# A stencil, an attention and two feed-forwards on one core: shared tiles, loads ahead of the barrier, looser stencil ends, and output halves between transposes

**Profiler page.** The page is one execution under the profiler, slowest core; times in us unless marked ns, Lnnn a source line. Parts: engine busy times, 40 slices in busy tenths (PEclk is TensorE's granted clock), DMA queues, the critical chain, the costliest instruction groups (busy, mean ns, idle before and its releaser), DMA issues. The chain is left out here.

```text
span 2797.5 us, 46255 instructions
## 1 busy us (share of the span) xinstructions
PE 2644.8 (95%) x17088; PEld 2035.9 (73%) x17088; DVE 1697.4 (61%) x3339; ACT 1024.7 (37%) x2160; POOL 1024.0 (37%) x761
## 2 busy tenths in 40 slices
PE   6984999999999999969999999999999999999997
PEld 2433777777777777657888888888787877877775
DVE  8974777777777777756444444445554564565543
ACT  1113666666666666611111111111223232322222
POOL 1004777777777777533100110012222322222210
PEclk9996999999999999989999999999999999999998
DMA  4324554646546455431011011104333343243311
GB/s 152 124 79 149 174 184 148 188 145 185 183 151 187 146 183 166 137 119 56 28 30 31 2 29 31 31 1 126 109 102 108 107 132 124 88 128 123 104 45 38
DMA packets 212632, 305.99 MB, mean 109 GB/s; under 512 B 14266, under 2 KB 93178, under 8 KB 209722
## 3 DMA queue, kind: packets, MB, share of 16 engines
q1 hardware_dynamic: 210682, 299.88, 34.1%
q0 software_dynamic: 1728, 3.16, 0.5%
HBM read 268.94 MB, written 34.05 MB: 108 GB/s over the span
## 5 line engine op out<-in xcount | busy, mean ns | idle before, releaser
L780 POOL TENSOR_TENSOR at_bias<-at_bias,at_mask 128x1024 f32<-128x1024 f32 x224 | 480.1, 2147 | 249.6 <-DMA at_bias<-in_fside_Bx16xSxS 248.3
L1145 DVE CUSTOM_DVE_ANT_0 at_bias<-at_bias,at_bank_score 128x512 f32<-128x512 f32 x512 | 338.1, 681 | 183.4 <-PE at_bank_score L1011 135.9
L96 PE MATMUL ff_bank_out<-ff_WH,ff_gH 128*128 128x512 f32 x1024 | 406.9, 397 | 1.9 <-DVE ff_gL L1903 1.9
L96 PE MATMUL ff_bank_hid<-ff_hH,ff_WH 128*128 128x512 f32 x1024 | 402.2, 393 | 2.8 <-DVE ff_WL L1856 2.8
L1633 ACT ACTIVATE ff_g<-ff_bank_hid,ff_b1c 128x512 f32<-128x512 f32 x256 | 175.5, 685 | 613.9 <-PE ff_bank_hid L98 613.9
L98 PE MATMUL ff_bank_out<-ff_WH,ff_gL 128*128 128x512 f32 x1024 | 400.3, 391 | 0.0
L97 PE MATMUL ff_bank_out<-ff_WL,ff_gH 128*128 128x512 f32 x1024 | 400.0, 391 | 0.0
L97 PE MATMUL ff_bank_hid<-ff_hL,ff_WH 128*128 128x512 f32 x1024 | 399.8, 390 | 0.0
L98 PE MATMUL ff_bank_hid<-ff_hH,ff_WL 128*128 128x512 f32 x1024 | 399.6, 390 | 0.0
L1903 DVE TENSOR_TENSOR ff_gL<-ff_g,ff_gH 128x512 fp32r<-128x512 f32 x256 | 179.9, 703 | 348.3 <-ACT ff_g L1633 343.8
L1532 POOL TENSOR_SCALAR ff_WH<-ff_stage 128x1024 fp32r<-128x1024 f32 x144 | 176.0, 1222 | 582.0 <-PE ff_bank_out L98 365.0
(11 more groups left out here) (305 smaller groups left out, 4285.9 us busy)
## 6 DMA issues: line engine op xcount, KB each, us to landing
at_bias<-in_fside_Bx16xSxS SPq DMA_DIRECT2D x256, 512.0 KB, 3.7
ff_stage<-in_L_cond_Wi SPq DMA_DIRECT2D x128, 256.0 KB, 2.7
ff_stage<-in_L_cond_Wo SPq DMA_DIRECT2D x128, 256.0 KB, 2.9
st_f<-in_x SPq DMA_DIRECT2D x8, 1024.0 KB, 6.9
x_after_layer<-st_y SPq DMA_DIRECT2D x8, 1024.0 KB, 4.8
at_x<-x_after_layer SPq DMA_DIRECT2D x32, 256.0 KB, 4.8
x_after_attention<-at_x SPq DMA_DIRECT2D x32, 256.0 KB, 2.2
ff_x<-x_after_attention SPq DMA_DIRECT2D x32, 256.0 KB, 4.3
```

The source lines that it names most:

```text
L96: pe.matmul(out, wh, xh, start=first, stop=False)
L780: pool.tensor_tensor(bias[i % NB][:, :, :], bias[i % NB][:, :, :], mask[:, i // 2 % R, :].unsqueeze(1).to_broadcast([P, 2, S]), ALU.add).t ...
L1145: dve.tensor_tensor_reduce(t, t, pS[u % HC][:, :], -1.0, 3.0e38, ALU.add, ALU.min, nmax[:, u % 4:u % 4 + 1]).then_inc(s_max, 1)
```

**Starting point.**

| what | value |
|---|---|
| median of three runs | 2799.47 us (2796.5 to 2800.07) |
| the profiled execution, its own time | 2799.17 us |
| its span in the profile | 2797.5 us |
| TensorE matmul busy | 2644.8 us (95%) |
| VectorE, ScalarE, GpSimd busy | 1697.4, 1024.7, 1024.0 us |
| 0 to 30 us: TensorE, VectorE busy | 4.10, 16.60 us |
| 60 to 100 us: TensorE, VectorE busy | 40.00, 39.59 us |
| 220 to 240 us: TensorE busy, granted clock | 2.48 us, 0.50 |
| 1200 to 1250 us: TensorE busy, granted clock | 29.72 us, 0.76 |
| load of one row group for the feed-forwards (256 KB) | 4.3 us from issue to landing |

**Computes.**

```python
# layer 0: finite differences on a 512 x 512 grid, one-sided at the borders
Af, Bf = A_grid[None] * f[:, None], B_grid[None] * f[:, None]
gradv_Af = _grad(Af[:, 0], 1) + _grad(Af[:, 1], 2)
gradvv_Bf = _grad2(Bf[:, 0], 1) + _grad2(Bf[:, 1], 2) + _grad(_grad(Bf[:, 2], 2), 1) + _grad(_grad(Bf[:, 2], 1), 2)
x = jnp.maximum(f + (-gradv_Af + gradvv_Bf * 0.5) * dt[:, None, None], 0.0)
# layer 1: attention (16 heads of 32) and a feed-forward of 2048
emb = jax.nn.silu(_sin_emb(timestep)) @ W_ada + b_ada
scale, shift = jnp.split(emb[:, None, :], 2, axis=-1)
h = _ln(x) * (1.0 + scale) + shift
scores = (h @ Wq + bq)(h @ Wk + bk)^T / math.sqrt(HEAD_DIM) + attention_bias, -inf where src_mask   # by head
x = x' + (softmax(scores) @ (h @ Wv + bv)) @ Wo + bo                                               # x' is h here
h = _ln(x) * g2 + beta2
x = x + _gelu2(h @ W1 + b1) @ W2 + b2
# layer 2: the feed-forward of one expert for each batch, then a layer norm
r = jax.nn.gelu(x @ Wi[e] + bi[e]) @ Wo[e] + bo[e] + x
x = (r - mu) * jax.lax.rsqrt(var + 1e-12) * gamma[e] + beta[e]
# layer 3: a low-rank response, scaled by a gate of the batch's mean
x = x + strength * ((x @ basis) @ basis.T[:, :R] @ resp_w.T + resp_b + safety_bias)
```

**Change tried.** Three tiles of [128, 4, 512] are shared by all stages. At the stencil's head the small loads go first on SyncE's queue, W_ada follows behind the grid B1, the first product on VectorE stands ahead of the embedding's last steps, and the scale-and-shift products come within batch 0. At its end the last batch's sums are made border rows first, its relu writes another tile, its store leaves the two border rows out, and nothing of it is waited for before the border rows are stored. Batch 0's rows, Wq and Wk are loaded ahead of the barrier, as are the feed-forwards' first rows within the attention's last batch. The attention's head splits Wq and Wk ahead of normalising x. In the feed-forwards, at each seam, two transposes, two rows of the last output chunk, two transposes and the other two rows follow each other.

```diff
 # build
+        shared = [ctx.enter_context(nc.sbuf_tensor(f"shared{k}", [P, R, D], F32)) for k in range(3)]
...
 # stencil
-        V = [sb(f"V{s}", [P, R, D]) for s in range(2)]
+        V = [shared[0], sb("V1", [P, R, D])]
...
 # stencil, SyncE, ahead of the grids
+            for dst, src in ((ti[:, :], a["itok_B_34_63"]...), (fr[:, :], a["freqs"]), (dtb[:, :], a["condB_dt"]...)):
+                sp.dma_start(dst, src).then_inc(s_small, 16)
             sp.dma_start(B2[:, :, :], rows_of(grids["B2"])).then_inc(b2_in, 16)
...
+            sp.wait_ge(b1_in, 16)
+            for half_, dst in enumerate(w_ada):
+                sp.dma_start(dst, wv[:, 2 * half_:2 * half_ + 2, :]).then_inc(s_wada, 16)
             sp.dma_start(f[1][:, :, :], rows_of(a["x"][1])).then_inc(s_f[1], 16)
...
 # stencil, SyncE, store(n)
-                sp.dma_start(rows_of(x_out[n]), y[slot][:, :, :]).then_inc(s_out[slot], 16)
+                if n < B - 1:
+                    sp.dma_start(rows_of(x_out[n]), y[slot][:, :, :]).then_inc(s_out[slot], 16)
+                    return
+                for p, r in ((slice(1, P - 1), slice(0, R)), (slice(0, 1), slice(1, R)), (slice(P - 1, P), slice(0, R - 1))):
+                    sp.dma_start(rows_of(x_out[n])[p, r, :], f[slot][p, r, :]).then_inc(s_last, 16)
...
 # stencil, SyncE, behind the loads of the border rows
+            sp.wait_ge(s_sum, B - 1)
+            sp.wait_ge(s_out[0], 16)
+            for r in range(R):
+                sp.dma_start(shared[0][:, r, :], tokens_at(x_out, 0)[:, r, :]).then_inc(s_rows[r] if r in (1, 2) else s_ahead, 16)
+            for tile, name, loaded in zip(shared[2:0:-1], ("Wq", "Wk"), s_weights):
+                sp.dma_start(tile[:, :, :], a[f"L1_cond_{name}"].rearrange("(k p) n -> p k n", p=P)).then_inc(loaded, 16)
             border_pre(B - 1)
...
             sp.wait_ge(s_eout, 32)
+            for p, r in ((0, 0), (P - 1, R - 1)):
+                sp.dma_start(shared[0][p:p + 1, r, :], tokens_at(x_out, 0)[p:p + 1, r, :]).then_inc(s_rows[r], 16)
+            sp.wait_ge(s_last, 48)
...
 # stencil, ScalarE, relu(n)
+                if n == B - 1:
+                    act.wait_ge(s_pre, n + 2)
+                    act.activation(f[slot][:, :, :], y[slot][:, :, :], ACT.Relu).then_inc(s_relu, 1)
+                    return
...
 # stencil, TensorE, batch 0, behind the Qm products
+                if n == 0:
+                    scale_and_shift()
...
 # stencil, VectorE
+            g_product(0)
             dve.wait_ge(s_aact, 2)
...
 # stencil, VectorE, final(n)
+                parts = ((0, R),) if n < B - 1 else ((0, 1), (R - 1, R), (1, R - 1))
...
 # attention
-        x = [sb(f"x{s}", [P, R, D]) for s in range(2)]
+        x = shared[0:2]
...
-        y = sb("y", [P, R, S])
+        y = shared[2]
...
 # attention, SyncE
-            for r in range(R):
-                load_x(0, 0, r)
             load_scale_shift(0)
-            for k, name in enumerate(("Wq", "Wk", "Wv", "Wo")):
-                if k >= 2:
-                    sp.wait_ge(s_wl, k - 1)
+            load_mask(0)
+            for i in range(3):
+                load_bias(0, i)
+            for k, name in ((2, "Wv"), (3, "Wo")):
+                sp.wait_ge(s_wl, k - 1)
                 sp.dma_start(stage[k], a[f"L1_cond_{name}"].rearrange("(k p) n -> p k n", p=P)).then_inc(s_w[k], 16)
...
+                    if n == B - 1 and u == 24:
+                        for r in range(R):
+                            sp.wait_ge(s_st[r], (B - 1) * 16)
+                            sp.dma_start(x[0][:, r, :], rows_at(x_out, 0)[:, r, :]).then_inc(s_next, 16)
...
 # attention, ScalarE
+            weights_high(0)
+            weights_high(1)
             for r in range(R):
                 xhat(0, 0, r)
-            weights_high(0)
-            weights_high(1)
             for m in range(C):
                 x_high(0, 0, m)
...
 # attention, VectorE
-            for r in range(R):
+            for r in (1, 2, 0, 3):
                 row_stats(0, 0, r)
             mean_var(0)
+            weights_low(0)
             dve.wait_ge(s_ab, 32)
...
-            weights_low(0)
             dve.wait_ge(s_const, 64)
...
+            for m in range(C):
+                x_low(0, 0, m)
             weights_low(1)
             dve.wait_ge(s_bq, 1)
-            for m in range(C):
-                x_low(0, 0, m)
...
 # feed-forwards
-        stage = [sb(f"stage{s}", [P, 2 * D]) for s in range(2)]
-        x = [sb(f"x{s}", [P, R, D]) for s in range(2)]
+        stage = [shared[2][:, 2 * s:2 * s + 2, :].rearrange("p a b -> p (a b)") for s in range(2)]
+        x = shared[0:2]
...
 # feed-forwards, SyncE
-            load_x(0)
             for g in range(FC):
                 load_unit(g)
...
 # feed-forwards, TensorE, behind the hidden chunks of a pass
-                if n + 1 < BATCHES:
-                    transposes(n + 1)
-                output(n, FC - 1)
+                for half in (range(0, 2), range(2, 4)):
+                    if n + 1 < BATCHES:
+                        transposes(n + 1, half)
+                    output(n, FC - 1, half)
```

More of the change, by code:

```diff
@@ L112, in shifted, with stencil @@
                                       pattern=[[-1, P]], channel_multiplier=1).then_inc(made, 1)
-def stencil(nc, a, x_out, edges, ada_rows):
+def stencil(nc, a, x_out, edges, ada_rows, shared, s_rows, s_weights):
     with ExitStack() as ctx:
@@ L137, in stencil @@
         G = sb("G", [P, R, W])
-        V = [sb(f"V{s}", [P, R, D]) for s in range(2)]
-        Qp = [sb(f"Qp{s}", [P, R, D]) for s in range(2)]
-        Qm = [sb(f"Qm{s}", [P, R, D]) for s in range(2)]
+        V = [shared[0], sb("V1", [P, R, D])]
+        Qp = [shared[1], sb("Qp1", [P, R, D])]
+        Qm = [shared[2], sb("Qm1", [P, R, D])]
         Xp = [sb(f"Xp{s}", [P, R, W]) for s in range(2)]
@@ L178, in stencil @@
         s_ewt = sem("edge_weights_set")
-        s_small = names.pool_dma_sem("small_loaded")
-        s_wada = names.pool_dma_sem("w_ada_loaded")
+        s_small = sem("small_loaded")
+        s_wada = sem("w_ada_loaded")
+        s_bada = names.pool_dma_sem("ada_bias_loaded")
+        s_last = sem("last_x_stored")
+        s_ahead = sem("outer_rows_loaded_ahead")
         s_edt = names.pool_dma_sem("edge_dt_loaded")
@@ L216, in _ @@
         def _(sp):
+            for dst, src in ((ti[:, :], a["itok_B_34_63"].rearrange("(a n) -> a n", a=1).to_broadcast([P, B])),
+                             (fr[:, :], a["freqs"]),
+                             (dtb[:, :], a["condB_dt"].rearrange("(a n) -> a n", a=1).to_broadcast([P, B]))):
+                sp.dma_start(dst, src).then_inc(s_small, 16)
             sp.dma_start(B2[:, :, :], rows_of(grids["B2"])).then_inc(b2_in, 16)
@@ L222, in _ @@
             sp.dma_start(A1[:, :, :], rows_of(grids["A1"])).then_inc(a1_in, 16)
+            wv = a["L1_cond_W_ada"].rearrange("(c p) n -> p c n", p=P)
+            sp.wait_ge(b1_in, 16)
+            for half_, dst in enumerate(w_ada):
+                sp.dma_start(dst, wv[:, 2 * half_:2 * half_ + 2, :]).then_inc(s_wada, 16)
             sp.dma_start(f[1][:, :, :], rows_of(a["x"][1])).then_inc(s_f[1], 16)
@@ L268, in _ @@
             for slot in range(2):
-                sp.wait_ge(s_out[slot], 16 * (B // 2))
+                sp.wait_ge(s_out[slot], 16 * (B // 2 - slot))
+            sp.wait_ge(s_ahead, 32)
             sp.wait_ge(s_ed, 14)
@@ L273, in _ @@
             sp.wait_ge(s_eout, 32)
+            for p, r in ((0, 0), (P - 1, R - 1)):
+                sp.dma_start(shared[0][p:p + 1, r, :], tokens_at(x_out, 0)[p:p + 1, r, :]).then_inc(s_rows[r], 16)
+            sp.wait_ge(s_last, 48)
         @blk.gpsimd
         def _(pool):
[L277 to L285, removed]
+            pool.dma_start(bada[:, :, :].rearrange("b h n -> b (h n)"), a["L1_cond_b_ada"].rearrange("(a n) -> a n", a=1).to_broadcast([B, 2 * D]),
+                           allow_slow_non_contiguous=True).then_inc(s_bada, 16)
             for k in range(2 * QS):
@@ L330, in _, with scale_and_shift @@
         def _(pe):
[L331 to L337, removed]
+            def scale_and_shift():
+                pe.wait_ge(s_wada, 32)
+                pe.wait_ge(s_a, 24)
+                for m in range(2):
+                    for c in range(C):
+                        t_ = pe.matmul(pa[:, m, :], emb[:, c, :], w_ada[c // 2][:, c % 2, m * D:(m + 1) * D],
+                                       start=(c == 0), stop=(c == C - 1))
+                t_.then_inc(s_ape, 1)
             pe.wait_ge(s_mat, 14)
@@ L390, in _ @@
             rounder = 1.5 * 2.0 ** 23
-            dve.wait_ge(s_small, 64)
+            dve.wait_ge(s_small, 48)
             dve.tensor_scalar(ndt[:, :], dtb[:, :], -1.0, None, ALU.mult).then_inc(s_ndt, 1)
@@ L413, in _, with g_product @@
             assert count[0] == 21
+            def g_product(n):
+                slot = n % 2
+                dve.wait_ge(s_f[slot], 16 * (n // 2) + 16)
```

(58 more changed lines are left out.)

**After the run.** New time over old: 0.9892, so faster.

The changed kernel takes 2769.74 us (median of four runs, 2768.22 to 2770.73) against 2799.77 us for the kernel before (four runs, 2796.5 to 2800.8). The ratio is 0.9892, with a 95% interval of 0.9877 to 0.9906: 30.0 us less, where 35.5 us less were forecast.

What follows compares the result with a forecast made beforehand. TensorE is nearly always busy inside stages, so savings survive only where it waits. Terms 8 + 3.5 + 9 + 4 + 11 = 35.5 us off the kernel before gave 2764 us, 8 times in 10 between 2751 and 2780.

Steps and rivals of the forecast that it cites:

- Seams: Fifteen feed-forward batch seams: output halves of about 2.3 us cover most of TensorE's 10.6 and 3.0 us waits, saving 11 us.
- Attention head: From stencil barrier to first scores: weight splits during the statistics bring x's low part some 13 us nearer, 9 us attention's.
- The price that the prediction feared: Loads pile up ahead of border rows and first row loads; split seams delay next batch's chunks 1 us each: 2808 us.
- Stencil head: Start of the stencil: VectorE starts near 10.5 us, then TensorE and VectorE are both full; about 8 us reach the end.
- Stencil end: Seam from stencil to attention: border rows overtaking the last store move the barrier up about 3.5 us.
- Feed-forward head: Start of the feed-forwards: four row loads leave the path, saving about 4 us.

**Why the prediction came out near, and where two terms were wrong.**

**The main cause.** The kernel became 30.0 us faster (2799.77 to 2769.74 us), and most of that is the split of the last output chunk between the transposes at the seams of the feed-forwards. With this split alone the kernel takes 2780.90 us, 18.8 us less than before; the traces give 17.0 us for the seams. The rest is earlier starts: 7.7 us at the stencil's head, and 1.8, 2.0 and 2.7 us at the stencil's end and at the heads of the attention and the feed-forwards. The forecast of 2764 us is only 5.7 us too low, and that is partly luck: the attention's term was 7 us too large and the seams' 6 us too small, and the two nearly cancel.

**Seams: mechanism right, size wrong (11 forecast, 17.0 measured).** The prediction said that TensorE's transposes wait 10.6 us for VectorE and 3.0 us for ScalarE, and that output halves would cover most of both. They cover all but 1.9 us, but these 13.6 us were not all that was lost. Of the 17.0 us, 11.7 are listed waits that went; the other 5.3 us stood in no listed wait, and TensorE's busy time in this stretch fell by 5.0 us (1535.3 to 1530.3), so nearly all of that loss had been counted as busy time. In the kernel before the first eight transposes at an expert seam took 1.03 us and the next eight 1.25 us, behind a listed wait of 1.05 us: another 0.22 us is lost within the group, ahead of the fourth chunk. At a plain seam the second group took 1.33 us behind a wait of 0.43 us. The length of a pass tells it whole: 93.35 to 92.52 us for a plain one, 98.34 to 96.97 us for an expert one. Seven times 0.83 and eight times 1.37 are 16.8 us. Listed wait and loss within the group make 1.27 of the 1.37 us and 0.73 of the 0.83 us; the last 0.1 us of a seam stays open. The prediction also took an output half for 2.3 us, which is six matmuls of 0.39 us; they overlap, and a half holds TensorE only 1.5 us (2054.83 to 2056.30 us in the kernel after). That was enough at fourteen of the fifteen seams; at the one from the plain to the expert passes 1.9 of 3.2 us of waiting are left. The price that the prediction feared, a later next batch, is not there: TensorE goes from the second half straight into the next pass's chunks.

**Attention head: the step that failed (9 forecast, 2.0 measured).** The prediction said that the low part of x would come some 13 us nearer, of which 9 us belong to the attention, because x, Wq and Wk are there at the barrier and the splits run during the statistics. That order came about. But the prediction looked only at VectorE, ScalarE and the loads. The change also puts the mask and the bias loads ahead of Wv and Wo, and with them GpSimd's mask and adds move onto the same microseconds as VectorE's scale and shift of x, which are on the path. Scale and shift took 7.21 + 4.41 = 11.62 us, against 2.73 + 2.49 = 5.22 us. One source line's four multiplies, in the changed kernel and in the one with GpSimd held back, shortest, median and longest in ns:

```profile
L1223 DVE TENSOR_TENSOR shared<-shared,at_scale x4: 712/2061/2603, 213.8 to 218.4; 128x512 f32<-128x512 f32 x4
```

```profile
L1224 DVE TENSOR_TENSOR shared<-shared,at_scale x4: 692/692/693, 213.7 to 215.8; 128x512 f32<-128x512 f32 x4
```

With GpSimd held back until VectorE was done, and no load moved, the kernel took 2762.51 us, 7.2 us less than the changed one, and the barrier-to-scores time fell from 45.16 to 38.87 us. Before the change it was 47.15 us, so without the collision this head brings 8.3 us, close to the 9 us forecast: the gain was made and given back to the collision. (The medians differ by 0.9 us more than this head does; four runs of one kernel spread over 2.5 to 3.5 us.) A second collision stands in both kernels: VectorE's subtraction for the low part of Wq now runs beside GpSimd's power of the variance, which took 2.98 us instead of 1.04 us before the change, and ScalarE waits 1.75 us for its outcome before it can normalise x. This is read from the traces; a kernel without it was not tried.

**Stencil head: right (8 forecast, 7.7 measured).** The prediction said that VectorE would start near 10.5 us and that TensorE and VectorE are both full from there, so only VectorE's gain counts. VectorE's first product started at 11.08 instead of 18.78 us, TensorE's first stencil product 18.2 us earlier, and the stencil's products ended 7.7 us earlier. VectorE's early start alone would not do. With TensorE's scale-and-shift products put back ahead of batch 0, VectorE's start unchanged, the kernel took 2775.94 us, 6.2 us more than the changed one, and TensorE ended the stencil at 202.50 instead of 192.68 us (200.38 us before the change). TensorE's new order alone was not tried; in the changed kernel TensorE waits 1.59 us for VectorE ahead of batch 1, so there VectorE sets the pace.

**Stencil end: half (3.5 forecast, 1.8 measured).** From TensorE's last product to the barrier it took 14.59 us and now takes 12.80 us. The last border rows no longer wait for the big store, which held SyncE for 3.5 us before: they are issued 6.7 us after TensorE's end instead of 10.8 us. But two small reloads of these rows follow their landing, and from that issue to the first instruction behind the barrier it now takes 6.08 us instead of 3.82 us. The reloads' own issue is 0.52 us of the difference; what the other 1.7 us are stays open.

**Feed-forward head: most of it (4 forecast, 2.7 measured).** Timeline of the kernel before, then of the kernel after:

```profile
1207.48 1.92 SPq L1408 DMA_DIRECT2D ff_x<-x_after_attention  x4
...
1217.76 0.17 DVE L1873 TENSOR_SCALAR ff_var<-ff_mv 128x4 f32<-128x4 f32 x1
1218.01 1.05 POOL L1537 TENSOR_TENSOR ff_rstd<-ff_var,ff_mhalf 128x4 f32<-128x4 f32 x1 [2.68 <-DVE ff_var L1873]
...
1222.70 3.99 PE L1701 MATMUL ff_bank_tr<-ff_ident,ff_xn 128*128 128x128 f32 x16 [19.75 <-DVE ff_xn L1883]
```

```profile
1198.97 0.17 DVE L1909 TENSOR_SCALAR ff_var<-ff_mv 128x4 f32<-128x4 f32 x1
...
1203.02 0.75 POOL L1557 DMA_DIRECT2D uv<-in_L_cond_V  x1
1203.78 1.05 POOL L1571 TENSOR_TENSOR ff_rstd<-ff_var,ff_mhalf 128x4 f32<-128x4 f32 x1
...
1208.47 3.99 PE L1735 MATMUL ff_bank_tr<-ff_ident,ff_xn 128*128 128x128 f32 x16 [17.20 <-DVE ff_xn L1919]
```

The row loads did leave the path: the variance is there 3.2 us behind the barrier's end (1195.90 us) instead of 10.5 us (1207.47 us). But GpSimd, which takes it to the power of -1/2, stands at its DMA issues until 1203.77 us, and so 4.6 us of the 7.2 us are spent waiting in its queue. This is read from the trace; a kernel with the power ahead of the issues was not tried.

**What to carry to other kernels.**

Before moving loads ahead, list what they release on every engine, and look where that work will fall: here mask and bias loads that nobody yet waited for set GpSimd to work in the very microseconds in which VectorE was on the path, and took back 6.4 us of VectorE's time. Read a seam's price from the length of a whole pass, not from the sum of the listed waits: here 5.3 of 17.0 us stood in none of them. Where two engines are both full, an earlier start counts only by the smaller of the two (here 7.7 us of VectorE, not 18.2 us of TensorE).

**What the runs showed of the hardware that was not expected.**

- VectorE and GpSimd did not share but took turns. A VectorE product of two SBUF tiles (128x512) took 0.69 us alone and up to 2.60 us while GpSimd added a mask to a bias tile, which takes 2.1 us by itself. The loss goes both ways: three such adds took 7.60 us then and 6.31 us when held back, and GpSimd's power of a 128x4 tile, usually 1.02 us, took 2.98 us while VectorE's subtraction of 128x2048 ran (2.30 us). The Trainium skill, SBUF — State Buffer, section "SBUF: two separate sides", says that a VectorE instruction with two SBUF inputs and a GpSimd instruction that reads SBUF exclude each other, and that the one that starts first keeps the shared port pair for the whole instruction. The trace agrees: 2.60 us are nearly one such add (2.1 us) and the product's own 0.69 us, 2.8 us together.
- A tiny load issued ahead of the large ones landed 2.8 us after its issue; the same load from GpSimd's queue, issued at 3.12 us beside SyncE's 1 MB loads, took 8.1 us. VectorE, which waited for it, began its small steps at 4.57 instead of 11.23 us. A 32 KB load that stayed on GpSimd's queue, but is now issued ahead of the large ones, took 3.0 instead of 7.9 us, which points to the place ahead of the large loads, not to the queue.
